# Cross attention scores of stage one, issued in groups of four heads instead of two

### Which function is being tuned?

```python
q = _nan_clean(proj(hs, Wq, bq, S))
k = _nan_clean(proj(at, Wk, bk, T))
v = _nan_clean(proj(at, Wv, bv, T))
scale = max(math.sqrt(HD), 1e-08)
scores = jnp.einsum('bhsd,bhtd->bhst', q, k) / scale
scores = jnp.clip(scores, -50.0, 50.0)
...
attend = (attention_mask.astype(jnp.float32) > 0.5)[:, None, None, :]
scores = jnp.where(attend, scores, -10000.0)
scores = jnp.clip(scores, -50.0, 50.0)
probs = jax.nn.softmax(scores, axis=-1)
...
probs = probs / (probs.sum(axis=-1, keepdims=True) + 1e-08)
ctx = jnp.einsum('bhst,bhtd->bhsd', probs, v)
```

### What was edited?

`cross_scores` is called once for every four heads (c = 0 to 3) in place of once for every pair. It issues the eight matmuls with the four heads innermost, each head on its own 32 rows of the array and its own bank, the same bank as before. The first pair is reported at the last matmul of head 1, the second at the last matmul of head 3. The wait ahead of it is for the clipping of both pairs of the four heads before.

```diff
-            def cross_scores(i, n):
-                if n >= 2:
-                    pe.wait_ge(sy["clipped_ready"], due("clipped_ready", i, 2 * (n - 1)))
+            def cross_scores(i, c):
+
+                if c:
+                    pe.wait_ge(sy["clipped_ready"], due("clipped_ready", i, 4 * c))
                 for kt in range(NT):
-                    for k in range(2):
-                        rows = slice((2 * (n % 2) + k) * HD, (2 * (n % 2) + k + 1) * HD)
-                        ins = pe.matmul(bank_pair(2 * (n % 2))[:, k, kt * S:(kt + 1) * S],
-                                        xkT[rows, n // 2, kt * P:(kt + 1) * P], qk[rows, n // 2, :],
-                                        start=True, stop=True)
-                ins.then_inc(sy["xs_psum"], 1)
+                    for r in range(HPC):
+                        rows = slice(r * HD, (r + 1) * HD)
+                        ins = pe.matmul(bank(r)[:, kt * S:(kt + 1) * S], xkT[rows, c, kt * P:(kt + 1) * P],
+                                        qk[rows, c, :], start=True, stop=True)
+                        if kt == NT - 1 and r % 2:
+                            ins.then_inc(sy["xs_psum"], 1)
...
                 for n in range(LPAIRS + 2):
-                    if n < LPAIRS:
-                        cross_scores(i, n)
+                    if n < LPAIRS and n % 2 == 0:
+                        cross_scores(i, n // 2)
```

### What did one profiled run look like?

How to read it: one execution, slowest core, us unless ns; L and a number is a source line. 1 busy time by engine, 2 the same in 40 slices (tenths; PEclk the granted TensorE clock), 3 DMA queues, 4 the chain that set the end, 5 groups by cost and what they waited for, 6 DMA issues and landing times. The chain is left out here.

```text
span 3243.7 us, 61051 instructions
## 1 busy us (share of the span) xinstructions
PE 3002.1 (93%) x22689; PEld 2415.5 (74%) x22689; DVE 2336.3 (72%) x4405; ACT 1597.0 (49%) x3656; POOL 808.9 (25%) x968
## 2 busy tenths in 40 slices
PE   7999999997999799999999949999999979999999
PEld 5666666664899688888888836666666668888888
DVE  5665666664776688888888756878786777777776
ACT  3323333432321455555555427666675755555555
POOL 1221121221554111111111043241423012222222
PEclk9999999998999899999999969999999989999999
DMA  6324332320121677777777631212120042222222
GB/s 266 125 71 170 124 130 101 122 100 18 54 60 35 212 252 241 238 251 243 239 245 249 234 103 63 79 45 81 43 68 12 8 141 85 75 76 75 75 75 69
DMA packets 144825, 401.85 MB, mean 124 GB/s; under 512 B 39056, under 2 KB 47760, under 8 KB 131680
## 3 DMA queue, kind: packets, MB, share of 16 engines
q1 hardware_dynamic: 106176, 323.30, 29.1%
q0 software_dynamic: 18976, 50.45, 5.3%
q10 hardware_dynamic: 19456, 25.18, 2.2%
HBM read 344.09 MB, written 54.76 MB: 123 GB/s over the span
## 5 line engine op out<-in xcount | busy, mean ns | idle before, releaser
L1465 POOL DMA_INDIRECT xg<-normed_rows,idx x128 | 125.3, 979 | 662.4 <-PE psum L1547 591.2
L2661 POOL TENSOR_TENSOR mixf<-act 128x256 f32<-128x256 f32 x128 | 143.6, 1122 | 470.4 <-DVE act L2942 470.4
L174 POOL TENSOR_SCALAR ve<-mv 128x1 f32<-128x1 f32 x112 | 37.0, 330 | 828.0 <-DVE mv L774 587.2
L1562 PE MATMUL psum<-xT_hi,wgu_hi 128*128 128x192 f32 (+1 forms) x1536 | 228.9, 271 | 4.2 <-ACT aT_lo L1529 4.2
L1562 PE MATMUL psum<-xT_lo,wgu_hi 128*128 128x192 f32 (+1 forms) x1536 | 223.6, 268 | 0.0
L1562 PE MATMUL psum<-xT_hi,wgu_lo 128*128 128x192 f32 (+1 forms) x1536 | 222.9, 267 | 0.0
L1601 DVE TENSOR_TENSOR wgu_lo<-wgu,wgu_hi 128x1408 fp32r<-128x1408 f32 x128 | 202.4, 1622 | 22.3 <-ACT wgu_hi L1489 22.2
L1562 PEld LDWEIGHTS psum<-xT_hi,wgu_hi 128*128 128x128 f32 (+1 forms) x1536 | 191.1, 183 | 28.8 <-ACT wgu_hi L1489 21.5
L1502 ACT ACTIVATE eth<-psum 128x192 f32<-128x192 f32 (+1 forms) x192 | 63.4, 330 | 299.1 <-PE psum L1562 299.1
L2019 ACT ACTIVATE scratch<-psum,smin 128x512 f32<-128x512 f32 x256 | 173.9, 686 | 65.5 <-DVE smin L2411 63.3
L1562 PEld LDWEIGHTS psum<-xT_lo,wgu_hi 128*128 128x128 f32 (+1 forms) x1536 | 191.2, 183 | 0.0
(11 more groups left out here) (436 smaller groups left out, 8544.2 us busy)
## 6 DMA issues: line engine op xcount, KB each, us to landing
wgu<-in_w_gu_dram SPq DMA_DIRECT2D x64, 1408.0 KB, 6.1
w_slot<-w_split SPq DMA_DIRECT2D x21, 2048.0 KB, 9.3
wd<-in_w_d_dram SPq DMA_DIRECT2D x64, 512.0 KB, 8.7
w_raw<-in_w_dram SPq DMA_DIRECT2D x128, 256.0 KB, 2.6
expert_out<-yo ACTq DMA_DIRECT2D x64, 256.0 KB, 5.2
w_slot<-w_split SPq DMA_DIRECT2D x28, 512.0 KB, 5.0
wd<-in_w_d_dram SPq DMA_DIRECT2D x64, 192.0 KB, 9.0
w_split<-w_slot SPq DMA_DIRECT2D x4, 2048.0 KB, 10.6
```

What stands on the lines that cost most here:

```text
L1465: pool.indirect_dma_start(out=xg[b][0:w, t, :], out_offset=None, in_=rows, in_offset=bass.IndirectOffsetOnAxis(ap=idx[b][0:w, t:t + 1], ax ...
L1562: ins = pe.matmul(bank(2 + m)[0:w, gu * CAP:(gu + 1) * CAP], wgu2[b][wp][:, gu, kc, m0:m0 + w], xT2[b][xp][:, kc, :], start=(i == 0 and kc ...
L2661: pool.tensor_tensor(mixf[:, g % LAG, :], act2[:, g % LAG, 0, :], act2[:, g % LAG, 1, :], ALU.add).then_inc(sy["f_mix"], 1)
```

### How fast was the old version?

| what | value |
|---|---|
| median of three runs | 3242.46 us (3240.74 to 3244.1) |
| the profiled execution | 3245.43 us |
| its span in the profile | 3243.7 us |
| PE busy | 3002.1 us, 93% of the span |
| DVE busy | 2336.3 us, 72% |
| ACT busy | 1597.0 us, 49% |
| granted TensorE clock, mean | 0.974 of full speed |
| the score matmuls (L663), all 8 sequences | 512 instructions, 97.3 to 779.5 us |
| clipping (L897), all 8 sequences | 128 instructions, 742 ns each |

### What was expected?

No engine is full in the cross attention; the cycle of scores, clipping, scores counts, and PE's order carries delay onward. Seven sequences at 1.4 us plus 2.2 us for the last give 12 us, so 3254.5 us, range 3246 to 3262 us.

### Did it help?

Run time stayed within half a per cent, up by 0.3%.

The changed kernel takes 3254.47 us (median of 12 runs, 3250.49 to 3258.08) against 3244.38 us for the kernel before in 12 runs alongside. The ratio is 1.003 with a 95% interval of 1.0021 to 1.0039: slower by about 10 us.

The account below looks back on a forecast made before the run.

Parts of the forecast that it names:

- The gain mostly exists already.: Cross attention scores: pairs 0 and 1 already run back to back in 1.16 us; pairs 2 and 3 hide under clipping.
- The strongest rival: Interleaved four heads finish in about half of 1.16 us, key projection hides DVE's pauses; about 3243 us; chance within 0.2%: 0.12.
- 1.05 us lost for the second and the fourth group, about 0.1 for the third.: Cross attention clipping: scores wait for the previous four heads' clipping, so last clipping ends near 494.5 instead of 492.26.
- the prediction's way: Last clipping, then 1.06 us of exponential and small waits, then last `cross_heads` near 495.6.
- The key projection absorbs the rest, 1.4 us per sequence.: Last `cross_heads` starts near 495.6 instead of 494.23 behind a key projection: 1.4 us lost in each of seven sequences.
- The last sequence takes the full 2.2 us.: No key projection there; its `cross_heads` waits for the exponential, so the full 2.2 us delay counts.
- The sum: Whole kernel: 7 x 1.4 + 2.2 = 12 us more, so 3254.5 us; later stages untouched.

### Why was the prediction right?

**The main cause.** In the changed kernel PE may start the scores of the next four heads only when DVE has clipped all four before. With one pair still in DVE's hands PE used to write the next one; now the two engines alternate. The kernel before with only these waits widened, its order of matmuls untouched, took 3257.24 us against 3244.76 (ratio 1.0039, interval 1.0025 to 1.0052), as slow as the change (1.003, 1.0021 to 1.0039). Its fifth sequence took the same 17.01 us from the first scores to the last value matmuls as the changed kernel, where the kernel before took 15.82 us.

**"The gain mostly exists already."** The prediction read that two pairs run back to back in 1.16 us. Right: four heads interleaved over four row groups took 1.15 us. With this form used only where DVE was idle anyway, the 15.82 us stayed as they were, and the time (ratio 1.0005, 0.9996 to 1.0014) was not to be told from before. The strongest rival, four heads in half the time, did not occur. The Trainium skill, in "TensorE: Matmul & The Clock Gate", part 3 on packing small matmuls, says that a weight load overlaps running matmuls only where its row group differs. The traces agree: the 8 loads of one pair, on two row groups, took 0.73 us, and the 16 of four heads, on four, 0.74 us. The 16 loads of two pairs issued back to back before took 0.76 us: they already sat on four row groups, so nothing was left to pack.

**"1.05 us lost for the second and the fourth group, about 0.1 for the third."** Right, a little too large. The prediction added up how much later each clipping starts. DVE's pauses ahead of the last three groups went from 0.22, 1.24 and 0.23 us to 1.24 each, so the last clipping ended 2.02 us later, where the prediction had 2.2. The terms hold one by one as well: with only the first of the three waits widened the last clipping ended 1.01 us later, with the first two also 1.01 us, with all three 2.02 us. Only the delay does not stay where it arose: with one wait widened the third group was on time and the fourth late in place of it.

What the prediction left out is a second way to the last value matmuls, PE's own order: the last scores stand ahead of the key projection and that ahead of the value matmuls. With the first wait alone widened the key projection started on time, only the exponential was late, and 0.18 us per sequence were left. With the first two widened the key projection itself started 1.01 us late, and the value matmuls with it; by the prediction's way alone it would have been 0.18 us. With all three the exponential came last again, and the value matmuls started 1.19 us late. So the omission did no harm to this forecast, since 1.01 us is less than 1.19, but it would have misjudged two of the three waits.

**"The key projection absorbs the rest, 1.4 us per sequence."** Right, somewhat too large: seven sequences lost 1.17 us each. The key projection on PE ended just before the last exponential (the value matmuls then waited 0.5 us from the last key weight load), so of the 2.02 us it hid about 0.8. The excess of 0.2 us is that of the clipping's terms: 0.1 us for the third group, whose pause was 1.24 us before and after, and twice 1.05 us where the pauses grew by 1.02 and 1.01 us.

**"The last sequence takes the full 2.2 us."** Not confirmed. Its last value matmuls stood only 0.4 us further back than its first scores (8.6 against 8.2 us). With the waits alone widened the figures were 9.2 and 9.4 us. In all these traces the granted clock fell to 1.2 GHz for 3.4 or 6.8 us within that sequence, each time at another place, and this outweighs what is looked for. With seven sequences at 1.17 us, 8.2 us of the measured 10 us are placed; the rest is within the interval of the ratio (6.8 to 12.7 us). An estimate from the fifth sequence, whose last clipping ended 2.02 us later: with no key projection to hide behind, the last sequence would lose 2.0 us, which would make 10.2 us in all. No trace shows it free of the clock's interval, so what it contributes stays open.

**The sum.** 12 us were forecast, 10.1 us measured. The mis-sized term is 1.4 us per sequence (measured 1.17); the 2.2 us of the last are not confirmed. That the forecast 3254.5 us and the measured 3254.47 us agree so closely is luck: the increase was forecast 1.9 us too large, and the kernel before took 3244.38 us alongside, 1.9 us more than the 3242.46 us from which the sum started.

### What carries over to other kernels?

A larger batch of matmuls that takes all the PSUM banks of a double buffer removes the double buffering: before merging two calls, ask which engine still reads the first half when the second is to be written. The Trainium skill says in "TensorEngine Tiling (Array Packing)", under PSUM Bottleneck, that tiling speeds up TensorE but not the emptying of PSUM; here the clipping of four heads stayed at 2.73 us while their scores took 1.15 us. The cost was that about 1.0 us of these 1.15 came out from under the clipping twice per sequence, of which the key projection hid a part again.

The waits of a loop are not to be priced one by one. The same delay of the last clipping, 1.01 us, cost 0.18 us where it came alone and 1.01 us where PE's own queue was late as well. Follow every way to the instruction on which the rest hangs, here the exponential and PE's order, and take the later one.

### What did the runs show of the hardware that was not expected?

Nothing of the chip's behaviour that bears on the cause was unexpected. The intervals at 1.2 GHz fell at different places in each profiled execution: up to 850 us both kernels had 41 us of them, but the changed one had one from 792.4 to 799.3 us and the kernel before one from 833.4 to 840.2 us. Between the two the same instructions were 8.6, then 10.9, then 7.8 us later in the changed kernel. A comparison of two profiled executions past such a place can so be off by some 3 us, of the size of what is looked for here.
